# Depthwise 5x5 filters as polyphase matmuls: q of all sets, k and v of the last two

**Profiler page.** The page is one execution under the profiler, slowest core; times in us unless marked ns, Lnnn a source line. Parts: engine busy times, 40 slices in busy tenths (PEclk is TensorE's granted clock), DMA queues, the critical chain, the costliest instruction groups (busy, mean ns, idle before and its releaser), DMA issues.

```text
span 609.2 us, 7664 instructions; the slowest of 8 cores (605.8 to 609.2 us)
## 1 busy us (share of the span) xinstructions
PE 571.9 (94%) x3044; PEld 332.9 (55%) x3044; DVE 445.4 (73%) x573; ACT 210.6 (35%) x356; POOL 20.5 (3%) x15
## 2 busy tenths in 40 slices
PE   0799999999999999999999759999999999999997
PEld 0344676666666667875544423454545555555563
DVE  4442677677667767663324949999999999999966
ACT  0310565665555565662204201421322222221000
POOL 0200000520000001000000000000000000000000
PEclk9999999999999999999999879999999999999999
DMA  8930200000000000000002850867067907680003
GB/s 235 281 139 2 103 1 2 34 1 1 1 0 2 1 1 1 0 1 2 0 1 47 201 125 1 186 146 196 15 141 153 220 0 157 137 185 2 1 0 138
DMA packets 14627, 43.56 MB, mean 72 GB/s; under 512 B 4608, under 2 KB 5376, under 8 KB 14208
## 3 DMA queue, kind: packets, MB, share of 16 engines
q1 hardware_dynamic: 13440, 40.98, 27.5%
q10 hardware_dynamic: 1152, 2.10, 0.9%
HBM read 14.42 MB, written 2.10 MB: 27 GB/s over the span
## 4 chain that ended last, share of the span: by engine, by line
PE 71%; DVE 17%; SPq 6%; DMA 3%; issue 2%; ACT 1%; POOL 0%; ACTq 0%; DVEq 0%
PE bank L480 10%; PE bank L501 10%; PE scores L617 9%; PE bank L490 8%; PE bank L529 8%; PE bank L591 7%; DVE side L956 6%; SPq L430 5%; DVE acc L956 5%; PE bank L518 5%; PE bank L471 5%; PE scores L633 4%; PE scores L650 2%; DMA u<-in_x 2%; PE bank L549 1%
## 5 line engine op out<-in xcount | busy, mean ns | idle before, releaser
L891 DVE TENSOR_REDUCE neg_max<-scores 128x1 f32<-128x1024 f32 x64 | 78.2, 1224 | 41.7 <-PE scores L617 40.1
L956 DVE SCALAR_TENSOR_TENSOR acc<-pad,dw_kv_sb,acc 128x1024 f32<-128x1024 f32 x80 | 102.1, 1277 | 6.3 <-ACT acc L659 6.3
L956 DVE SCALAR_TENSOR_TENSOR side<-pad,dw_kv_sb,side 128x1024 f32<-128x1024 f32 x72 | 91.9, 1276 | 0.0
L529 PE MATMUL bank<-x,w_sb 128*128 128x512 f32 x192 | 85.4, 595 | 2.2 <-ACT k_t L659 1.5
L659 ACT ACTIVATE probs<-scores,neg_max 128x1024 f32<-128x1024 f32 x64 | 71.4, 1116 | 38.6 <-DVE neg_max L891 36.8
L617 PE MATMUL scores<-k_st,q_st 128*128 128x512 f32 x256 | 80.1, 435 | 0.6 <-ACT probs L659 0.6
L490 PE MATMUL bank<-ident,probs 128*128 128x128 f32 x512 | 66.3, 272 | 0.5 <-DVE k_st L876 0.5
L490 PEld LDWEIGHTS bank<-ident,probs 128*128 128x128 f32 x512 | 59.3, 141 | 7.6 <-DVE k_st L876 0.7
L480 PE MATMUL bank<-u,wqk_sb 128*128 128x512 f32 x128 | 59.9, 616 | 3.3 <-ACT u L659 3.3
L501 PE MATMUL bank<-pt,vy 128*64 128x256 f32 x512 | 58.8, 382 | 0.6 <-DVE pt L896 0.6
L529 PEld LDWEIGHTS bank<-x,w_sb 128*128 128x128 f32 x192 | 35.4, 190 | 43.7 <-issue 41.6
(11 more groups left out here) (80 smaller groups left out, 502.3 us busy)
## 6 DMA issues: line engine op xcount, KB each, us to landing
kv_shifted<-pad SPq DMA_DIRECT2D x112, 144.0 KB, 3.3
shifted<-qpad SPq DMA_DIRECT2D x64, 153.0 KB, 3.4
w_sb<-in_w SPq DMA_DIRECT2D x4, 768.0 KB, 7.8
u<-in_x SPq DMA_DIRECT2D x4, 512.0 KB, 7.5
wqk_sb<-in_w0qk SPq DMA_DIRECT2D x4, 512.0 KB, 8.2
x<-in_x SPq DMA_DIRECT2D x1, 2048.0 KB, 12.7
wproj_sb<-in_wproj SPq DMA_DIRECT2D x1, 2048.0 KB, 18.5
out<-y ACTq DMA_DIRECT2D x8, 256.0 KB, 2.1
```

The source lines that it names most:

```text
L529: last = mm(b[:], w1_sb[:, k, t, :], x1[:, k, h * HALF:(h + 1) * HALF], start=(k == 0), stop=(k == CB - 1))
L891: v.tensor_reduce(neg_max[:, n % 4:n % 4 + 1], scores[n % 2][:], AX_X, ALU.max, negate=True)\
L956: v.scalar_tensor_tensor(dst, pads[d % 2][:, ty:ty + H, tx:tx + W], dw_kv_sb[:, d, taps[i]:taps[i] + 1], so_far, ALU.mult, ALU.add).then_i ...
```

**Starting point.**

| what | value |
|---|---|
| time, median of 3 runs | 611.07 us (610.8 to 611.69) |
| span of the profiled execution, slowest core | 609.2 us |
| spans of the 8 cores | 605.8 to 609.2 us |
| TensorE (PE) busy | 571.9 us (94%) |
| VectorE (DVE) busy | 445.4 us (73%) |
| ScalarE (ACT) busy | 210.6 us (35%) |
| chain that ended last, by engine | PE 71%, DVE 17%, SyncE's issues 6%, DMA 3% |
| mean granted TensorE clock | 0.988 to 0.997 of full speed |

**Reference program.**

```python
qkv = _conv(x, w_qkv)                        # 512 -> 1536 channels, 1x1
agg = _conv(_conv(qkv, w_dw, groups=w_dw.shape[0], pad=2),   # 5x5, one filter for each channel
            w_pw, groups=GROUPS_PW)          # 1x1 within 192 groups of 8 channels
qkv = jnp.concatenate([qkv, agg], axis=1)
...
q, k = relu(q), relu(k)                      # heads of 8 channels; v gets a row of ones
vk = jnp.einsum('bhdn,bhen->bhde', v, k)
out = jnp.einsum('bhde,bhen->bhdn', vk, q)
out = out[:, :, :-1] / (out[:, :, -1:] + EPS)
return x + _conv(out, w_proj)                # 1024 -> 512 channels, 1x1
```

**Modification.** All four q blocks and the k and v blocks of sets 2 and 3 (the eight entries of IMAGES) are filtered on TensorE in a polyphase form. ScalarE splits the block into the four phases of 2x2 pixel blocks (`img`). SyncE writes it to DRAM (`image`) and reads it back three times, shifted by one pixel block, as 32 rows (8 channels by 4 phases) for each of 16 groups (`im`, 96 partitions); it reads the weights of that block from DRAM too (`wc`). One matrix product then takes the taps of three columns of pixel blocks, all 8 input channels and all phases at once, and gives 32 rows: 3 products for each of 16 groups, of 256 columns. ScalarE copies the result out; TC transposes it for k and v, and for q it goes through DRAM (`mixed`) into `q_agg`. There is one `im` and one `wc`, and the reads of a block wait for the products of the block before (`pc_done`). GpSimd builds the weights in layer 0 and SyncE stores them in DRAM (`fused`). CONVQ, KVC and their copies go. The four k and v blocks of sets 0 and 1 have 23 taps each on VectorE and 2 on ScalarE. The diff, cut to its core:

```diff
-KV_SHIFTS = [(0, 0), (0, 1), (1, 0), (1, 1)]
-KV_MOVES = [0, 1, 1, 1, 1, 1, 1, 2]
-KV_PAIRS = [(d, m) for d, moves in enumerate(KV_MOVES) for m in range(moves)]
-KV_BLOCKS = [d for d, moves in enumerate(KV_MOVES) if moves]
-TENSOR_TAPS = [[y * TAPS + 2 * m + x for m in range(moves) for y, x in KV_SHIFTS] for moves in KV_MOVES]
-OTHER_TAPS = [[i for i in range(TAP_STEPS) if i not in done] for done in TENSOR_TAPS]
-SCALAR_TAPS = [taps[:1 if moves else 2] for taps, moves in zip(OTHER_TAPS, KV_MOVES)]
-VECTOR_TAPS = [taps[1 if moves else 2:] for taps, moves in zip(OTHER_TAPS, KV_MOVES)]
...
+IMAGES = [(0, 0), (1, 0), (2, 1), (2, 0), (2, 2), (3, 1), (3, 0), (3, 2)]
+PHASES = 4
+HB, WB = H // 2, W // 2
+BLOCKS = HB * WB
+HPB, WPB = HP // 2, HP // 2
+PIX = HPB * WPB
+REACH = 3
+GROUP_ROWS = DIM * PHASES
+ROWS_IM = REACH * GROUP_ROWS
+SPAN_IM = PIX - REACH + 1
+QIMAGES = [n for n, (j, t) in enumerate(IMAGES) if t == 0]
+CONV_BLOCKS = [d for d in range(2 * SETS) if (d // 2, 1 + d % 2) not in IMAGES]
+assert CONV_BLOCKS == list(range(len(CONV_BLOCKS)))
+SCALAR_TAPS = [list(range(2)) for _ in CONV_BLOCKS]
+VECTOR_TAPS = [list(range(2, TAP_STEPS)) for _ in CONV_BLOCKS]
...
+    for n, (j, t) in enumerate(IMAGES):
+        read = ("TC",) + IMAGES[n - 2] + (1,) if n >= 2 and IMAGES[n - 2][1] else None
+        add(10 * j + 4, ("PC", n), 5.3, ("IM", n), ("PC_READ", n - 2) if n >= 2 else None, ("PC", n - 1) if n else None, read)
...
+                n = to_read[0]
+                made = [done.get(("P1",) + IMAGES[n] + (1,), never)] + ([done.get(("PC", n - 1), never)] if n else [])
                 if max(made) < never:
-                    out.append(("KV_COPIES", d))
-                    done["KV_COPIES", d] = max(made) + 13.0
-                    to_copy.pop(0)
+                    out.append(("IMR", n))
+                    done["IM", n] = max(made) + 8.0
...
+    image = nc.dram_tensor("image", (len(IMAGES), P, PHASES * PIX), F32, kind="Internal").ap()
+    fused = nc.dram_tensor("fused", (len(IMAGES), P, PHASES, REACH, REACH * GROUP_ROWS), F32, kind="Internal").ap()
+    mixed = nc.dram_tensor("mixed", (SETS, HEADS_SET // QUADS, P, BLOCKS), F32, kind="Internal").ap()
...
+        wc = sb("wc", [ROWS_IM, HEADS_SET, REACH, GROUP_ROWS])
+        im = sb("im", [ROWS_IM, HEADS_SET, PIX])
+        mix = [sb(f"mix{i}", [P, L])[:] for i in range(2)]
...
+                elif step[0] == "IMW":
+                    n = step[1]
+                    for which, count in copies(*[("P1",) + IMAGES[n] + (h,) for h in range(2)]):
+                        sp.wait_ge(emptied[which], count)
+                    sp.dma_start(image[n], img[n % 2].rearrange("p f a b -> p (f a b)")).then_inc(image_out[n % 2], 16)
+                elif step[0] == "IMR":
+                    n = step[1]
+                    sp.wait_ge(image_out[n % 2], 16 * (n // 2 + 1))
+                    if n == 0:
+                        for i in range(2):
+                            sp.wait_ge(fused_out[i], 16 * len(range(i, len(IMAGES), 2)))
+                    else:
+                        sp.wait_ge(pc_done, n)
+                    rows = image[n].rearrange("(g c) (f i) -> (c f) g i", c=DIM, f=PHASES)
+                    for sx in range(REACH):
+                        sp.dma_start(im[sx * GROUP_ROWS:(sx + 1) * GROUP_ROWS, :, 0:SPAN_IM],
+                                     rows[:, :, sx:sx + SPAN_IM]).then_inc(im_in, 16)
+                    rows = fused[OF_IMAGES.index(IMAGES[n])].rearrange("(g c) f s m -> (c f) s g m", c=DIM)
+                    for sx in range(REACH):
+                        sp.dma_start(wc[sx * GROUP_ROWS:(sx + 1) * GROUP_ROWS].rearrange("p g a m -> p g (a m)"),
+                                     rows[:, sx]).then_inc(im_in, 16)
...
+                    sp.wait_ge(pc_read, QIMAGES[j] + 1)
+                    sp.dma_start(mixed[j].rearrange("q p b -> p q b"),
+                                 mix[QIMAGES[j] % 2].rearrange("p (q b) -> p q b", b=BLOCKS)).then_inc(mixed_out, 16)
+                    sp.wait_ge(mixed_out, 16 * (j + 1))
+                    if j >= 2:
+                        sp.wait_ge(product, products(("NUM", 1, j - 2, 2)))
+                    sp.dma_start(q_agg[j % 2], mixed[j].rearrange("q p b -> (q p b)").rearrange("(p t) -> p t", p=P))\
+                        .then_inc(q_agg_in[j % 2], 16)
...
+                elif kind == "TC":
+                    _, j, t, h = step
+                    n = IMAGES.index((j, t))
+                    pe.wait_ge(pc_read, n + 1)
+                    for i in range(4):
+                        at = i * BLOCKS + h * P
+                        last = transpose(b[:, i * P:(i + 1) * P], mix[n % 2][:, at:at + P], ident[:])
...
-                elif step[0] == "CONVQ":
-                    _, j, h = step
-                    if j == 0 and h == 0:
-                        pe.wait_ge(wq_step, 2)
-                    if h == 0:
-                        pe.wait_ge(shifted_in, 16 * QUADS * len(SHIFTS) * (j + 1))
-                    if j:
-                        pe.wait_ge(qagg_done, 2 * (j - 1) + h + 1)
-                    for m, (my, mx) in enumerate(MOVES):
-                        for c in range(QUADS):
-                            rows = slice(my + h * H // 2, my + (h + 1) * H // 2)
-                            last = mm(scores[0][c * QUAD:(c + 1) * QUAD, h * HALF:(h + 1) * HALF],
-                                      wq[:, j * QUADS + c, m, :], shifted[:, c, rows, mx:mx + W],
-                                      start=(m == 0), stop=(m == len(MOVES) - 1))
-                    last.then_inc(convq_done, 1)
...
+                elif step[0] == "PC":
+                    n = step[1]
+                    pe.wait_ge(im_in, 16 * 2 * REACH * (n + 1))
+                    if n >= 2:
+                        pe.wait_ge(pc_read, n - 1)
+                    seen = im[:].rearrange("p g (a b) -> p g a b", b=WPB)
+                    for quad in range(HEADS_SET // QUADS):
+                        for dy in range(REACH):
                             for c in range(QUADS):
-                                rows = slice(h * H // 2, (h + 1) * H // 2)
-                                last = mm(scores[1][c * QUAD:(c + 1) * QUAD, h * HALF:(h + 1) * HALF],
-                                          wkv[:, KV_PAIRS.index((d, m)) * QUADS + c, :],
-                                          kv_shifted[:, c, rows, 2 * m:2 * m + W],
-                                          start=(m == 0), stop=(m == KV_MOVES[d] - 1))
-                    last.then_inc(kvc_done, 1)
+                                g = quad * QUADS + c
+                                last = mm(scores[n % 2][c * QUAD:(c + 1) * QUAD, quad * BLOCKS:(quad + 1) * BLOCKS],
+                                          wc[:, g, dy, :], seen[:, g, dy:dy + HB, 0:WB],
+                                          start=(dy == 0), stop=(dy == REACH - 1))
+                    last.then_inc(pc_done, 1)
...
+                    if (j, t) in IMAGES:
+                        n = IMAGES.index((j, t))
+                        if n >= 2:
+                            act.wait_ge(image_out[n % 2], 16 * (n // 2))
+                        rows2 = slice(PAD // 2 + h * HB // 2, PAD // 2 + (h + 1) * HB // 2)
+                        split = ps[:].rearrange("p (a y b x) -> p y x a b", y=2, x=2, b=WB)
+                        for y in range(2):
+                            fn(img[n % 2][:, 2 * y:2 * y + 2, rows2, PAD // 2:PAD // 2 + WB], split[:, y], ACT.Copy)
...
+                elif kind == "PC":
+                    n = step[1]
+                    j, t = IMAGES[n]
+                    act.wait_ge(pc_done, n + 1)
+                    if n >= 2:
+                        j2, t2 = IMAGES[n - 2]
+                        if t2 == 0:
+                            act.wait_ge(mixed_out, 16 * (j2 + 1))
+                        else:
+                            act.wait_ge(product, products(("TC", j2, t2, 1)))
+                    fn(mix[n % 2], scores[n % 2][:], ACT.Copy if t == 2 else ACT.Relu).then_inc(pc_read, 1)
...
+            for n in range(len(IMAGES)):
+                sp.wait_ge(fused_made, n + 1)
+                sp.dma_start(fused[n], made_w[:, n % 2].rearrange("p f s a c m -> p f s (a c m)")).then_inc(fused_out[n % 2], 16)
```

More of the change, by code:

```diff
@@ L39 @@
 TAP_STEPS = TAPS * TAPS
-KV_SHIFTS = [(0, 0), (0, 1), (1, 0), (1, 1)]
-KV_MOVES = [0, 1, 1, 1, 1, 1, 1, 2]
-KV_PAIRS = [(d, m) for d, moves in enumerate(KV_MOVES) for m in range(moves)]
-KV_BLOCKS = [d for d, moves in enumerate(KV_MOVES) if moves]
-TENSOR_TAPS = [[y * TAPS + 2 * m + x for m in range(moves) for y, x in KV_SHIFTS] for moves in KV_MOVES]
-OTHER_TAPS = [[i for i in range(TAP_STEPS) if i not in done] for done in TENSOR_TAPS]
-SCALAR_TAPS = [taps[:1 if moves else 2] for taps, moves in zip(OTHER_TAPS, KV_MOVES)]
-VECTOR_TAPS = [taps[1 if moves else 2:] for taps, moves in zip(OTHER_TAPS, KV_MOVES)]
[L54 to L62, removed]
```

(181 more changed lines are left out.)

91 lines of the change are left out of this document (22 added, 69 removed).

**Effect.** The edit cost 9.5% of the run time.

The changed kernel takes 668.8 us against 610.8 us, medians of five runs each; the ratio is 1.0951, 95% interval 1.0936 to 1.0967. That is 9.5% slower, outside the forecast range and on the other side.

The account below looks back on a forecast made before the run. It took the serial read-products chain through one buffer as the bound: from about 433 us, six blocks of 17 + 5.4 + 2 make 146, plus about 16 behind the last, 595; predicted 594 us, 573 to 622.

Parts of the forecast that it names:

- its worst case, 22 us a read: Layer 1 polyphase reads: short runs move well under 210 GB/s, a block's read takes 22 us, ending at 625 us; slower overall 0.27.
- the tail of that sum: End of the time sum: 2 us of waiting per block, and about 16 us of work behind the last block.
- 2 of waiting: Each of the six last polyphase blocks: 2 us of waiting, added to 17 us of read and 5.4 of products.
- 16 us behind the last one: After the last polyphase block: its transposes, attention and projections add about 16 us.
- the forecast's loop: One input and one weight buffer put read, products, read in series: six times 17 + 5.4 + 2 us, 146 us.
- a forecast 44: TensorE's polyphase products: eight blocks of 96 half-column instructions at 5.4 us each, 44 us in all.
- the channel mix, forecast to halve from 15.8 us: TensorE's L549: half of its 15.8 us goes, part of the 83 us of work removed.
- the lighter load: TensorE loses about 35 us net and VectorE about 77; TensorE's work alone would end near 576 us.
- it stops being the limit: VectorE in layer 1: 60 of 152 taps at 1.28 us go, about 77 us, so it no longer limits.

**Why the prediction missed.**

**What it foresaw.** It said that TensorE and VectorE were both full in layer 1 before, that TensorE would lose about 35 us of work and VectorE 77, and that a serial loop (read, products, next read, through one buffer) would take back most of it, ending at 594 us (573 to 622), with 69% for a gain. It gave its worst case, 22 us a read, as 625 us. The kernel took 668.8 us.

**The main cause.** The step that failed was the tail of that sum, "2 of waiting" a block and 16 us behind the last one. It took for granted that each engine does what is ready. Here every engine works through a fixed list, made from an assumed 8 us between a projected block and its products, where the trace shows about 3 us of write (where nothing else moved) and 15.1 to 17.1 us of read. PE stood 69.5 us before the products, with projections behind them in its list that waited for none of these reads. That order was the main cause of the loss: with that one constant raised to 18 us, and the same work, transfers and buffers, the kernel took 603.4 us (one run; the kernel before took 610.37 beside it) and PE waited 0.6 us for reads. In that order the forecast's loop is nearly right: products 22.7 to 24.7 us apart, where 24.4 was forecast, and the last ones over at 576.6 us, where the sum had 579; only the tail behind them was 25.0 us and not 16. So the sum priced a kernel whose list fits its reads, which this one's did not. The Trainium skill, page "PSUM — Partial Sum Buffer", section "Engine vs sequencer instructions", states that the queues of ScalarE, VectorE and GpSimd are strictly first in, first out and that matrix products start in program order; by that rule a wrong order costs just such waits, and the trace agrees: nothing overtook the waiting products.

**Where it went: 41 us by the end of the last products, 30 behind them.** The forecast had them end at 579 us; they ended at 620.4. First, the third block's products began at 468.1 us, not about 450: VectorE stood 13.2 and 15.0 us in its own list, before an attention step and an output projection that waited for PE, which waited for reads, and so it finished the taps of the second block that it filters itself late: their channel mix ran on PE at 423.9 us, and at 400.8 with the constant at 18 us. Then two of the five distances between products were 37.4 and 34.7 us against 24.4 forecast, each with the next block's projection placed behind the products. Behind the last products came 46.3 us, not 16, with 27.6 us of output projections in one piece. With the constant at 13 us, which puts the projections of the blocks where 18 us puts them but has 30 of the 48 output projections ahead of the last products and not 39, the kernel took 613.9 us (one run). That speaks for the loop made longer as most of the loss; it is not a pure test, since the list of the change has only 19 of them there.

**Mis-sized by the waits: the products.** The forecast was 5.4 us a block. That is right at the full clock: 5.39 us for the fifth block in the changed kernel, and for six of eight with the order mended. But after 7 to 14 us of standing idle the products took 7.3 to 8.6 us, 61.2 us for all eight, against 45.8 with the order mended. The stretch from 468 to 477 us, behind 11.19 us of idle time, has a mean granted clock of 0.64, so it was partly at the lower of the two levels, 1.2 GHz, and partly at 2.4; from 451 to 458 us with the order mended it is 1.00. The Trainium skill, page "TensorE: Matmul & The Clock Gate", section "What's actually happening", describes a gate that halves the array's clock after it has been idle; these rows agree. So idle time was paid for twice. TensorE lost 15 us of work (571.9 to 556.5), not 35, and the 61.2 us for a forecast 44 is most of that miss. Even with the order mended it lost 21.4 and not 35: the output projections, some of them behind other waits, took 62.0 us where they took 57.9 before, and the channel mix, forecast to halve from 15.8 us, took 11.4.

**Right: the read.** 17 us a block was forecast, and 17.1 us came for the first block, 16.5 for the second and 15.1 to 15.8 for later ones. The rival that ended at 625 us, a read of 22 us with dear short runs, was not the way it went wrong: with the weights' part of the later reads left out, six cores were 21.9 us faster, 3.1 us a block, about its share of the bytes. With all later reads left out, in the order of the change, the same six cores spanned 591.7 to 595.7 us, 69.6 less on average than with them.

**Right in direction, but worth little: the lighter load.** With the order mended the kernel is 7 us faster than before (one run against eight), though PE's load is 21.4 us less and it waits only 0.6 us for reads. PE still waits 13.0 us for the taps of VectorE, of which the forecast had said that it stops being the limit. What the loop itself then costs was not isolated.

**What to carry to other kernels.**

Where engines run fixed lists, an assumed duration in the program that makes the lists is a part of the kernel: compare each with the trace, since here one that was some 10 us short, used for eight blocks, cost 65 us of 669. When a forecast says "this transfer takes 17 us" and the diff says 8, price what stands behind the wait in the same list, and what of it feeds the next transfer. And look first at the idle field of the group that waits for a new transfer: if its engine has ready work behind it, change the order before the buffers.

**What was not expected of the hardware.**

After a wait of 7 us or more the next 96 products ran up to 1.6 times as long (8.60 against 5.39 us), so a stand costs more than its length. The extra time did not grow with the stand: behind 13.61 us they took 7.42 us, behind 7.34 us 8.01; with the constant at 13 us they took 7.07 us behind a stand of 1.95 us (granted clock 0.79 from 505 to 513 us) and 5.39 behind one of 2.40 (1.00 from 559 to 565 us). The read of 2.6 MB in runs of 1,288 and 384 bytes, from DRAM on all eight cores at once, took 15.1 to 17.1 us from first issue to last landing, some 150 to 170 GB/s; the 384-byte runs cost no more than their share of the bytes, 3.1 us a block.
